# Gated cross-attention and top-2 expert layer: the pair list by rank, loaded tile by tile

## The edit

The list is laid out by rank: a record's place is expert * 4096 + rank, where before the rank was split in its low seven bits and the rest. That takes one operation of VectorE in place of five. A tile's 128 records now lie side by side, and SyncE loads them per tile (1 KB) into the ring `pair`, up to six tiles ahead of their use at least, guarded by four semaphores; before, SyncE loaded the whole list once and VectorE copied each tile's column. GpSimd's gather waits for that load in place of VectorE's copy. In the routing, pairs of operations over the two token tiles are merged (`vv`, `Mh`, `prod`), and in the tables eight operations that sum up tile counts become a product with a triangle and a reduction; some waits between independent operations go. The list's first fill is done in three transfers.

```diff
-        list_v = list_dram.ap().rearrange("(p c) w -> p c w", p=P)
+        list_v = list_dram.ap().rearrange("(c p) w -> c (p w)", p=P)
+        tile_v = list_dram.ap().rearrange("(c p) w -> c p w", p=P)
...
+        def sync_tile(sp, it, k):
+            if at := tile_at(it, k, -6):
+                i, kk, n = at
+                col = table(sp, tabc, n, LCOLS - 1)
+                wait(sp, "scattered", (n - RING + 1) * 16)
+                wait(sp, f"pair_in{kk % 4}", (i * (RING // 4) + kk // 4) * 16)
+                sp.dma_start(pair[:, kk, :], tile_v[bass.ds(col, 1)].squeeze(0)).then_inc(s[f"pair_in{kk % 4}"], 16)
...
             sp.wait_ge(s["list_out"], 16 * T * TOPK * B)
-            sp.dma_start(lst[:, :, :], list_v).then_inc(s["list_back"], 16)
-            sp.wait_ge(s["list_filled"], 16)
-            sp.wait_ge(s["list_back"], 16)
+            sp.wait_ge(s["list_filled"], FILLS * 16)
+            sp.wait_ge(s["tables"], NTAB)
+            run_tiles(sp, sync_tile)
...
-                for t in range(T):
-                    V.tensor_scalar(vv[:, t:t + 1], mv[:, t, 1:2], 1.0 + EPS, EPS * EPS, ALU.mult, ALU.add).then_inc(s["ln1"], 1)
+                V.tensor_scalar(vv[:, 0:T], mv[:, 0:T, 1], 1.0 + EPS, EPS * EPS, ALU.mult, ALU.add).then_inc(s["ln1"], 1)
...
-            for t in range(T):
-                V.tensor_tensor(Mh[:, t, :], oh[:, t, 0, :], oh[:, t, 1, :], ALU.add).then_inc(s["route1"], 1)
+            V.tensor_tensor(Mh[:, :, :], oh[:, :, 0, :], oh[:, :, 1, :], ALU.add).then_inc(s["route1"], 1)
...
-            for t in range(T):
-                V.tensor_tensor(prod[:, t, :, :], oh[:, t, :, :], pos[:, t:t + 1, :].broadcast_to([P, TOPK, NE]), ALU.mult).then_inc(s["route2"], 1)
+            V.tensor_tensor(prod[:, :, :, :], oh[:, :, :, :], pos[:, :, :].unsqueeze(2).broadcast_to([P, T, TOPK, NE]), ALU.mult).then_inc(s["route2"], 1)
...
-            wait(dve, "route2", c * NR2 + 8)
+            wait(dve, "route2", c * NR2 + 5)
+            V.scalar_tensor_tensor(adr[:, :], idxf[:, :, :].rearrange("p t s -> p (t s)"), float(COLS * P),
+                                   rk[:, :, :].rearrange("p t s -> p (t s)"), ALU.mult, ALU.add).then_inc(s["route2"], 1)
+            wait(dve, "route2", c * NR2 + 7)
             V.tensor_tensor(wts[:, :, 1], wts[:, :, 0], ed[:, :], ALU.mult).then_inc(s["route2"], 1)
             V.tensor_scalar(tok[:, :], tok[:, :], float(S), None, ALU.add).then_inc(s["route2"], 1)
-            V.tensor_copy(rki[:, :], rk[:, :, :].rearrange("p t s -> p (t s)")).then_inc(s["route2"], 1)
-            wait(dve, "route2", c * NR2 + 11)
-            V.tensor_scalar(rka[:, :], rki[:, :], P - 1, None, ALU.bitwise_and).then_inc(s["route2"], 1)
-            V.tensor_scalar(rkb[:, :], rki[:, :], 7, None, ALU.logical_shift_right).then_inc(s["route2"], 1)
-            wait(dve, "route2", c * NR2 + 13)
-            V.scalar_tensor_tensor(adf[:, :], rka[:, :], float(LCOLS), rkb[:, :], ALU.mult, ALU.add).then_inc(s["route2"], 1)
-            wait(dve, "route2", c * NR2 + 14)
-            V.scalar_tensor_tensor(adr[:, :], idxf[:, :, :].rearrange("p t s -> p (t s)"), float(COLS), adf[:, :], ALU.mult, ALU.add).then_inc(s["route2"], 1)
...
-            if at := tile_at(it, k, -3):
-
-                i, kk, n = at
-                col = table(dve, tabc, n, LCOLS - 1)
-                if isinstance(n, int) and n == 0:
-                    wait(dve, "list_back", 16)
-                wait(dve, "scattered", (n - RING + 1) * 16)
-                V.tensor_copy(pair[:, kk, :], lst[:, bass.ds(col, 1), :].squeeze(1)).then_inc(s["pair_done"], 1)
...
-            link(V.tensor_copy(cum[:, 0:1], ntf[:, 0:1]))
-            for n in range(1, NE):
-                link(V.tensor_tensor(cum[:, n:n + 1], cum[:, n - 1:n], ntf[:, n:n + 1], ALU.add))
+            link(V.tensor_tensor(trin[:, :, :], tri[:, :, :], ntf[:, :].unsqueeze(1).broadcast_to([P, NE, NE]), ALU.mult), settled=False)
             link(V.tensor_scalar(d32[:, :], ntf[:, :], -1.0, float(COLS), ALU.mult, ALU.add))
+            link(V.tensor_reduce(cum[:, :], trin[:, :, :], AX.X, ALU.add))
...
-                wait(pool, "pair_done", n + 1)
+                wait(pool, f"pair_in{kk % 4}", (i * (RING // 4) + kk // 4 + 1) * 16)
```

More of the change, by code:

```diff
@@ L117, in flamingo @@
         prod, rk = sb("prod", [P, T, TOPK, NE], f32), sb("rk", [P, T, TOPK], f32)
-        rki, rka, rkb = (sb(n, [P, T * TOPK], i32) for n in ("rki", "rka", "rkb"))
-        adf, adr = sb("adf", [P, T * TOPK], f32), sb("adr", [P, T * TOPK], i32)
+        adr = sb("adr", [P, T * TOPK], i32)
+        tri, trin = sb("tri", [P, NE, NE], f32), sb("trin", [P, NE, NE], f32)
         tok, rec = sb("tok", [P, T * TOPK], f32), sb("rec", [P, T * TOPK, 2], i32)
-        lst = sb("lst", [P, LCOLS, 2], i32)
+        lst = sb("lst", [P, P, 2], i32)
         RING = 12
@@ L148, in flamingo @@
                  "route1 route2 edelta wsplit wsplit_hi "
-                 "tables list_back pair_done gathered0 gathered1 gT_ps gT_hi gT_lo up_done silu_done hid_done hT_ps hT_hi hT_lo "
+                 "tables pair_in0 pair_in1 pair_in2 pair_in3 gathered0 gathered1 gT_ps gT_hi gT_lo up_done silu_done hid_done hT_ps hT_hi hT_lo "
                  "down_done y_done scattered").split()
@@ L182, in flamingo @@
         LOOP0, LOOP1 = 2, B - 2
+        NR1, NR2, NLN1, NLN2, NTAB = 8, 10, 8, 5, 12
         def before(order, b, use):
@@ L309, in flamingo @@
         SMALL, N_LO = 6 * 16, 4 * KC + KC + 2
+        def sync_tile(sp, it, k):
[5 more added lines that the diff above has]
+                sp.dma_start(pair[:, kk, :], tile_v[bass.ds(col, 1)].squeeze(0)).then_inc(s[f"pair_in{kk % 4}"], 16)
+        FILLS = -(-LCOLS // P)
         @block.sync
@@ L337, in _ @@
             run_first(sp, sync_step, (-1, 1), (-1, LAST))
-            sp.wait_ge(s["list_init"], 2)
-            sp.dma_start(list_v, lst[:, :, :]).then_inc(s["list_filled"], 16)
+            sp.wait_ge(s["list_init"], 3)
+            for at in range(0, LCOLS, P):
+                rows = min(P, LCOLS - at)
+                sp.dma_start(list_v[at:at + rows], lst[0:rows, :, :].rearrange("p r w -> p (r w)")).then_inc(s["list_filled"], 16)
             run_steps(sp, sync_step, (0, 0))
@@ L345, in _ @@
             sp.wait_ge(s["list_out"], 16 * T * TOPK * B)
-            sp.dma_start(lst[:, :, :], list_v).then_inc(s["list_back"], 16)
-            sp.wait_ge(s["list_filled"], 16)
-            sp.wait_ge(s["list_back"], 16)
+            sp.wait_ge(s["list_filled"], FILLS * 16)
+            sp.wait_ge(s["tables"], NTAB)
+            run_tiles(sp, sync_tile)
+            for n in range(max(TILES - 4, 0), TILES):
+                sp.wait_ge(s[f"pair_in{n % 4}"], (n // 4 + 1) * 16)
         def mm3(pe, out_ap, lh, ll, rh, rl, first, last, check=True):
@@ L488, in tensor_step @@
                 last.then_inc(s["p1_full"], 1)
-        NR1, NR2, NLN1, NLN2, NTAB = 9, 15, 9, 5, 18
         def tensor_tile(pe, it, k):
@@ L885, in route_ranks @@
             V.reciprocal(den[:, :], den[:, :]).then_inc(s["route2"], 1)
-            for t in range(T):
-                V.tensor_tensor(prod[:, t, :, :], oh[:, t, :, :], pos[:, t:t + 1, :].broadcast_to([P, TOPK, NE]), ALU.mult).then_inc(s["route2"], 1)
+            V.tensor_tensor(prod[:, :, :, :], oh[:, :, :, :], pos[:, :, :].unsqueeze(2).broadcast_to([P, T, TOPK, NE]), ALU.mult).then_inc(s["route2"], 1)
         def route_places(dve, b):
             V, c = nc.vector, b - 2
-            wait(dve, "route2", c * NR2 + 5)
+            wait(dve, "route2", c * NR2 + 4)
             V.tensor_reduce(rk[:, :, :].rearrange("p t s -> p (t s)"), prod[:, :, :, :].rearrange("p t s n -> p (t s) n"), AX.X, ALU.add).then_inc(s["route2"], 1)
@@ L982, in _ @@
                 V.tensor_scalar(tok[:, n:n + 1], cst[:, C_TOK:C_TOK + 1], float(P * (n // TOPK)), None, ALU.add).then_inc(s["const_ready"], 1)
-            V.tensor_copy(lst[:, :, 0], cst[:, C_PAD:C_PAD + 1].broadcast_to([P, LCOLS])).then_inc(s["list_init"], 1)
+            for at in (0, P // 2):
+                V.tensor_scalar(lst[:, at:at + P // 2, 0], cst[:, C_J:C_J + P // 2], float(NTOK + at), None, ALU.add).then_inc(s["list_init"], 1)
+            e8 = cst[:, C_E8:C_E8 + NE]
+            V.tensor_tensor(tri[:, :, :], e8.unsqueeze(2).broadcast_to([P, NE, NE]), e8.unsqueeze(1).broadcast_to([P, NE, NE]),
+                            ALU.is_ge).then_inc(s["const_ready"], 1)
             V.memset(lst[:, :, 1], 0).then_inc(s["list_init"], 1)
@@ L1006, in _, with link @@
             t = 0
-            def link(ins):
+            def link(ins, settled=True):
                 nonlocal t
@@ L1011, in link @@
                 ins.then_inc(s["tables"], 1)
-                dve.wait_ge(s["tables"], t)
+                if settled:
+                    dve.wait_ge(s["tables"], t)
             dve.wait_ge(s["p1_free"], turn(P1, "R", B + 1, -2) + 1)
@@ L1024, in _ @@
```

(8 more changed lines are left out.)

## The computation

```python
# x (16, 256, 256), ctx (16, 77, 256): cross-attention with 16 heads, then top-2 of 8 experts
x = x + tanh(g_xattn[0]) * attention(layernorm(x), ctx, lens, ...)
def ffn(x):                                     # 4096 tokens, E 256, H 512, N 8
    gate_logits = einsum('ble,en->bln', x, gate_kernel)
    top_k_weights, top_k_indices = lax.top_k(gate_logits, 2)
    softmax_probs = softmax(top_k_weights)
    weights = zeros_like(gate_logits).at[b_idx, l_idx, top_k_indices].set(softmax_probs)
    mult = silu(einsum('ble,neh->blnh', x, w0)) * einsum('ble,neh->blnh', x, w1)
    return einsum('blne,bln->ble', einsum('blnh,nhe->blne', mult, wo), weights)
x = x + tanh(g_ffn[0]) * ffn(layernorm(x))
```

## The kernel as it stood

| | |
|---|---|
| median of 3 runs | 1034.47 us (1034.0 to 1036.43) |
| profiled execution | 1034.4 us, its span 1032.6 us |
| busy: PE, DVE, ACT, POOL | 928.6, 725.8, 550.5, 635.9 us |
| GpSimd scatter of results (out_dram), issues | x71, 1580 ns each on POOL |
| GpSimd gather of rows (xn_rows), issues | x71, 986 ns each on POOL |
| GpSimd scatter of records (pair_list), issues | x64, 1175 ns each on POOL |

### Its profile

The page is one execution under the profiler, slowest core; times in us unless marked ns, Lnnn a source line. Parts: engine busy times, 40 slices in busy tenths (PEclk is TensorE's granted clock), DMA queues, the critical chain, the costliest instruction groups (busy, mean ns, idle before and its releaser), DMA issues.

```text
span 1032.6 us, 28133 instructions
## 1 busy us (share of the span) xinstructions
PE 928.6 (90%) x8655; PEld 693.4 (67%) x8691; DVE 725.8 (70%) x1984; ACT 550.5 (53%) x1575; POOL 635.9 (62%) x665
## 2 busy tenths in 40 slices
PE   6899998998998998998998988269999999999994
PEld 6678876776776776776776776236666666666662
DVE  6679899999999999999999988623433434343431
ACT  3567766666666666666666666023433434343331
POOL 2757577777777767767767764425555555555552
PEclk9899999999999999999999999679999999999998
DMA  6121221221221221221221221013333333333332
GB/s 219 58 63 37 78 69 30 76 67 30 76 67 30 76 67 30 76 67 30 76 67 30 64 69 39 25 38 58 62 53 52 56 56 56 56 61 51 53 61 26
DMA packets 84243, 60.77 MB, mean 59 GB/s; under 512 B 44466, under 2 KB 76674, under 8 KB 84194
## 3 DMA queue, kind: packets, MB, share of 16 engines
q1 hardware_dynamic: 68514, 41.44, 14.2%
q0 software_dynamic: 15680, 18.69, 11.5%
HBM read 36.77 MB, written 18.29 MB: 53 GB/s over the span
## 4 chain that ended last, share of the span: by engine, by line
PE 32%; DMA 23%; DVE 17%; issue 15%; ACT 7%; POOL 2%; DVEq 1%; SPq 1%; ACTq 1%; POOLq 0%
DMA out_dram<-o,pair 21%; PE bank L353 6%; PE bank L355 6%; PE bank L354 6%; ACT e L602 3%; PE bank L407 3%; ACT oTh L609 2%; DVE nmx L742 2%; DVE qp L794 2%; DVE qt L799 2%; DVE vl L827 2%; PE bank L397 1%; PE bank L547 1%; PE bank L429 1%; DVE idxf L865 1%
## 5 line engine op out<-in xcount | busy, mean ns | idle before, releaser
L602 ACT ACTIVATE e<-bank,nmx 128x77 f32<-128x77 f32 x512 | 124.5, 330 | 159.7 <-DVE nmx L742 159.7
L1110 POOL DMA_INDIRECT out_dram<-o,pair x71 | 112.2, 1580 | 137.7 <-ACT o L693 84.8
L915 DVE TENSOR_TENSOR xTl<-bank,xTh 128x256 bf16<-128x256 f32 x71 | 30.2, 425 | 191.6 <-ACT xTh L677 191.6
L1060 POOL TENSOR_TENSOR qt<-qs,cst 128x256 f32<-128x256 f32 x128 | 97.0, 777 | 66.3 <-DVE adr L908 40.5
L677 ACT ACTIVATE xTh<-bank 128x256 f16<-128x256 f32 x71 | 27.3, 384 | 190.6 <-PE bank L516 190.6
L1072 POOL TENSOR_TENSOR ql<-qp,qh 128x512 bf16<-128x512 f32 x64 | 82.0, 1281 | 64.6 <-ACT qh L627 64.4
L407 PE MATMUL bank<-cst,e 128*77 128x128 f32 x512 | 84.7, 288 | 17.7 <-ACT e L602 17.6
L748 DVE TENSOR_TENSOR pTl<-bank,pTh 77x512 bf16<-77x512 f32 x128 | 86.8, 678 | 15.3 <-ACT pTh L594 15.1
L594 ACT ACTIVATE pTh<-bank 77x512 f16<-77x512 f32 x128 | 77.4, 605 | 35.5 <-PE bank L407 35.3
L1105 POOL DMA_INDIRECT xin<-xn_rows,pair x71 | 70.0, 986 | 37.5 <-issue 20.1
L1097 POOL DMA_INDIRECT pair_list<-rec,adr x64 | 75.2, 1175 | 24.2 <-issue 15.2
(11 more groups left out here) (209 smaller groups left out, 3145.3 us busy)
## 6 DMA issues: line engine op xcount, KB each, us to landing
stage<-in_L_ffn_w_kernel_dram SPq DMA_DIRECT2D x32, 256.0 KB
kbd<-kst SPq DMA_DIRECT2D x128, 38.5 KB, 2.2
xin<-in_x_dram SPq DMA_DIRECT2D x16, 256.0 KB
stage<-in_L_ffn_wo_kernel_dram SPq DMA_DIRECT2D x16, 256.0 KB
xres<-in_x_dram SPq DMA_DIRECT2D x16, 256.0 KB
out_dram<-xres SPq DMA_DIRECT2D x16, 256.0 KB, 2.2
xn_rows<-xn SPq DMA_DIRECT2D x16, 256.0 KB, 2.4
cin<-in_ctx_dram SPq DMA_DIRECT2D x16, 77.0 KB
```

The costliest lines, as they stand in the source:

```text
L602: last = nc.scalar.activation(e[:, j % 2, cols], bS[j % 2][:, cols], ACT.Exp, bias=nmx[:, j % 2, h:h + 1])
L1060: Q.tensor_tensor(qt2[:, a, :], qs[:, 1 - a, :], cst[:, col:col + S], ALU.mult).then_inc(s["qt2_done"], 1)
L1110: Q.indirect_dma_start(out, bass.IndirectOffsetOnAxis(pair[:, kk, 0:1], 0), yw[:, kk % 2, :], None, compute_op=ALU.add).then_inc(s["scatte ...
```

## On the chip

Run time went down by 1.2%.

| | before | after |
|---|---|---|
| median, us | 1034.28 (1034.0 to 1036.43) | 1021.35 (1020.97 to 1023.14) |
| ratio of the times | | 0.9876, 95% interval 0.9864 to 0.9889 |
| profiled execution: its time, its span, us | 1034.4, 1032.6 | 1023.14, 1021.0 |
| up to SyncE's first store of x1 | 93.35 | 94.87 |
| from there to the last store of x1 (15 intervals) | 557.67 | 542.88 |

The last four lines cut the two profiled spans at the same events; they add up to the spans. All of the gain is in the part between the stores of x1, stage one: 14.8 us in the 15 intervals between 16 stores. The other three parts are together 3.2 us longer.

What follows compares the result with a forecast made beforehand. Stage one was taken as nearly full on TensorE and VectorE, with the chain of waits on both; stage two as a string of result scatters. 1034.5 - 5 - 2 + 1 = 1028.5 us, range 1017 to 1038 us.

Steps and rivals of the forecast that it cites:

- the 0.9 us per batch taken from VectorE: Stage one: four of ten place operations go (0.6 to 0.7 us), plus three merges; 15 us over 16 batches.
- the cut to a third of it: Stage one: the chain of waits runs partly on PE, so only 5 us of the 15 us counts.
- The three merges, counted at 0.1 us each: Stage one, VectorE: each of three merged operations saves some 0.1 us per batch.
- Between the stages -2 us: From last records through scatter and list load: earlier places give 1.5 us, shorter tables help too; -2 us.
- 1.5 us forecast: Between the stages: last places come about 0.7 us sooner, and those of the batch before as well; 1.5 us.
- the register load and the dropped copy cancel: Between the stages: SyncE's added register load ahead of the list load offsets VectorE's removed copy behind it.
- In stage two +1 us: Stage two: a small load in flight beside a result scatter costs 0.02 us a tile, +1 us over 71 tiles.
- the 0.02 us a tile: Stage two: cost per tile of a transfer of 128 pieces of 8 bytes beside a result scatter.
- the strongest danger: Stage two: small loads lengthen each scatter 0.2 us, 14 us over 71 tiles, giving 1041 us; slower by over 0.3%: 0.15.

## Looking back

### Why the prediction was wrong

**The direction held, the size did not.** 1028.5 us was forecast, 5.8 us less than the 1034.28 us that the kernel before takes; it became 1021.35 us, 12.9 us less. The direction was right, and the 0.9 us per batch taken from VectorE was within 0.2 us of what the batch gained; the cut to a third of it was wrong.

**The failed step: "so I count a third of it, 5 us".** The prediction found 0.9 us per batch taken from VectorE in stage one, 15 us over 16 batches, and then cut it to a third, since the chain of waits (the work that ended last, followed back from the end of the kernel) ran on TensorE where most of it stood. The batches became 1.09 us shorter (38.81 to 37.72 us), stage one as a whole 14.8 us from its first to its last store of x1. That VectorE's queue sets the period, and not TensorE, is the main cause, and three runs show it. With the four operations that had worked out a record's place put back as idle work behind the routing, the batch took 38.43 us; with them ahead of the place VectorE's stretch grew by 0.66 us and the period by 0.66 us. With 0.86 us of TensorE's work per batch left out, in the very stretch in which the chain was on TensorE, the batch took 37.74 us, as with that work.

The chain follows one way back from the end, and at each step goes to whatever came last. With two engines over 90% busy it changes from one to the other by tenths of a microsecond and says nothing of how much the other had to spare. The prediction had in hand what does: in the timeline VectorE's rows follow each other with hardly a gap, 1.7 us of waits in 38.8 us and none over 0.4 us. It gave VectorE's 149.00 us of 160 beside TensorE's 148.15, and then let the chain choose between them.

**The rival that wasn't seen.** GpSimd stood idle for 3.13 us in each batch until VectorE had the place of the records, and the change cut that to 2.40 us. It could have been the whole gain. It isn't: with the four operations put back behind the routing GpSimd was released as early as in the changed kernel, and yet 0.71 of the 1.09 us were gone; with them ahead it was released 0.65 us later, and the batch took no longer. Released 1 us later it did cost, 1.14 us per batch, by a 0.41 us wait of VectorE and by operations of VectorE that took longer beside GpSimd's. Whether a much earlier release would gain something stays open: where GpSimd did one product ahead of its wait, it came out only 0.33 us sooner, and the batch took 37.68 us.

**The three merges, counted at 0.1 us each**, made the batch 0.04 us longer when they alone were undone from the changed kernel. The prediction priced the operations that go and took the others to stay as they are. They don't: beside GpSimd's work some take up to 1.1 us longer, as laying one batch before over one batch after shows. From before to after, working out the records' places gave 0.78 us, the merged sum of the two chosen experts (`Mh`) with what stands before it 0.53 us and the last query product, which the change doesn't touch, 0.32 us, while the merged `vv` (the variances of the first layer norm) took 1.29 us where two operations had taken 0.22, and lost 0.75 us. So that the sum of the pieces, 0.9 us, came near the measured 1.09 us is in part luck.

**Between the stages -2 us was forecast, +0.55 us came** (22.75 to 23.30 us from the last store of x1 to the first gather). The last records were issued 1.09 us sooner, of 1.5 us forecast. The load and GpSimd's start behind it shortened by 1.40 us (3.97 to 2.57 us). Against that, the last scatter of records landed after 4.01 us where it had taken 2.11 us, and SyncE needed 1.2 us from there to the load, for registers, where it had needed 0.1 us; the prediction let the register load and the dropped copy cancel, and didn't think of the scatter at all.

**In stage two +1 us was forecast**, for small loads beside the scatters; the part grew by 1.1 us (358.83 to 359.95 us). That isn't a proof: no run measures the 0.02 us a tile that it was made of, and six other kernels with the same loads had 356.8 to 360.9 us there. TensorE, which stood idle between the stages, had a granted clock of 0.50 (1.2 GHz) for 10.0 us after the first gather, and for 8.4 us before the change, but that doesn't explain it either: among the six it did so for 10.0 us in one with 357.3 us and for 8.6 us in one with 359.9 us. A result scatter took 3.8 us to land (median) in both traces, so the strongest danger, each scatter longer by 0.2 us, did not come.

**The start** is 1.5 us longer in the profiled execution, but in the kernels that share its start it varied from 92.97 to 94.87 us, so it can't be put down to the change.

### What to carry to other kernels

Where an engine's queue has no gaps, price a removed instruction at its whole step in the queue, from one start to the next, wherever the chain of waits runs; a chain through a second busy engine is no discount until that engine's own gaps are counted. A wait of one engine for another is worth only what it delays next: move it both ways and see where it begins to cost. When records are moved closer together in memory for the reader's sake, look at what the writer's scatter takes to land, above all the last one. And when operations move in time, compare the lengths of those that stay: what they now run beside can take or give as much as the operations removed.

### What the hardware did unexpectedly

A VectorE operation can take 1 us longer when it starts beside one of GpSimd. VectorE and GpSimd of the changed kernel in one batch, and in the one batch that took 36.69 us:

```profile
322.59 1.15 POOL L1078 TENSOR_TENSOR w1l<-stage,w1h 128x512 f32 x1
...
322.60 1.69 DVE L809 TENSOR_TENSOR qp<-qt 128x512 f32<-128x512 f32 x1
```
```profile
285.90 1.70 POOL L1078 TENSOR_TENSOR w1l<-stage,w1h 128x512 f32 x1
...
285.91 0.68 DVE L809 TENSOR_TENSOR qp<-qt 128x512 f32<-128x512 f32 x1
```

Both start within 0.01 us of each other; in the first VectorE's takes 1.69 us and GpSimd's 1.15 us, in the second it is 0.68 and 1.70 us. The sums fit one of the two going first and the other waiting for it. When GpSimd's comes first the batch is 1.03 us longer (37.72 against 36.69 us), which is why the periods of this kernel jump by 1 us. In the kernel before the product took 0.68 us in some batches and 1.65 us in others too, but where it took 0.68 us the operation ahead of it (`prod`) took 1.88 us in place of 0.84, and the period stayed within 0.1 us.

The Trainium skill, "SBUF — State Buffer", section "Who interferes with whom", says that a VectorE instruction with two inputs in SBUF contends with a GpSimd instruction that reads SBUF. The trace agrees: both operations above have two inputs in SBUF, and VectorE's own 0.68 us begins about when GpSimd's 1.15 us are over (322.59 + 1.15 = 323.74; 322.60 + 1.69 - 0.68 = 323.61).

It isn't only large operations, nor only those with two inputs: `vv`, which reads one input and has 128x2 elements, took 1.29 us beside a subtraction of GpSimd, and 0.17 us in the kernel in which GpSimd is released 1 us later.

The scatter of 128 records of 8 bytes landed after 2.11 us (the last one) with the places spread over the list, and after 4.01 us with the places of an expert side by side; the median of the 64 in the changed kernel was 4.1 us. It isn't the last one alone: the scatters come in 15 groups, and from the issue of a group's last one to the last completion it took 2.1 to 3.4 us before and 3.0 to 6.3 us after. In all seven kernels with the new layout the first load was issued 5.2 to 6.6 us after the last scatter's start, of which some 1.2 us are SyncE's registers in the trace of the changed kernel; before it was 2.19 us. That the neighbouring addresses are the reason was not tried by itself.
